# A 25th column of ones in the layer-3 grams gives x2's sum over d

## The edit

`bd` gets a 25th column for each of its rows, filled once at the head by VectorE with the block mask (ones on the diagonal blocks), so that the gram's 25th field is the plain sum of x2 over d. A gram matmul has 100 columns in place of 96, and a gram copy 400 elements in place of 384. The tile z2h and its 16 reductions on VectorE are gone. ScalarE's copy of z2 into `za` reads the 25th field of `gram`; the copy of the next batch's grams waits for it. In the last unit that copy comes after the gram copies. The contractions of a unit now wait for x2's copy, two units back, in place of the reduction.

```diff
-        bd = sb("bd", [P, 4 * NP, GRP, F])
-        gram = sb("gram", [P, F, 4 * SH])
+        bd = sb("bd", [P, 4 * NP, GRP, F + 1])
+        gram = sb("gram", [P, F + 1, 4 * SH])
-        z2h = sb("z2h", [P, NU * SH])
...
-                ins = nc.scalar.activation(bd[:, :, j, :], ps[:, x0t_bank(k), 0:4 * NP * F].rearrange("r (a f) -> r a f", f=F),
+                ins = nc.scalar.activation(bd[:, :, j, 0:F], ps[:, x0t_bank(k), 0:4 * NP * F].rearrange("r (a f) -> r a f", f=F),
...
                 if layers3:
                     act.wait_ge(z3_ready, layers3)
+                    act.wait_ge(z2_copied, layers3)
...
+            def copy_z2(b, k0, n):
+
+                act.wait_ge(gram_copied, 2 * (k0 + n))
+                if b == len(BATCHES):
+                    act.wait_ge(gram_copied_v, 1)
+                for p in range(2):
+                    ins = nc.scalar.activation(
+                        columns(za[H:P, :], k0, n)[:, p, :, :],
+                        gram[H * p:H * p + H, F, 0:2 * SH * n].rearrange("r (c s) -> r c s", s=SH), ACT.Copy)
+                ins.then_inc(z2_copied, 1)
...
-            copy_z(b, k0, n, 1)
             act.wait_ge(gram_ready, NU)
             nc.scalar.activation(*gram_half(NU - 1 - start_of, 0), ACT.Copy).then_inc(gram_copied, 1)
+            copy_z2(b, k0, n)
             copy_z3b(b, n)
...
-            def reduce_z2(u):
-
-                dve.wait_ge(x2_copied, u + 1)
-                nc.vector.tensor_reduce(z2h[:, SH * u:SH * u + SH].rearrange("r (g s) -> r g s", g=NG),
-                                        ps[:, X2B + u % 2, :].rearrange("r (g d s) -> r g s d", g=NG, d=D), AX_X, ALU.add
-                                        ).then_inc(z2_reduced, 1)
...
+            nc.vector.tensor_copy(bd[:, :, :, F], mask.unsqueeze(1).to_broadcast([P, 4 * NP, GRP])).then_inc(bd_ones, 1)
...
-                for u in range(NU - 1):
-                    if g == due(NC * u + NC - 1):
-                        reduce_z2(u)
...
-            reduce_z2(NU - 1)
             dve.wait_ge(gram_ready, NU)
             nc.vector.tensor_copy(*gram_half(NU - 1 - 2 * k0, 1)).then_inc(gram_copied_v, 1)
...
                 if q == 0 and u > 1:
-                    pe.wait_ge(z2_reduced, u - 1)
+                    pe.wait_ge(x2_copied, u - 1)
...
             def gram_of(u, g):
-                n = GRP * F
+                n = GRP * (F + 1)
...
             def grams(u):
                 pe.wait_ge(x2t_copied, u + 1)
                 pe.wait_ge(bd_built, u // 2 + 1)
+                pe.wait_ge(bd_ones, 1)
```

More of the change, by code:

```diff
@@ L211, in cin_tower @@
         x2_copied = sem("x2_copied")
-        z2_reduced = sem("z2_reduced")
+        bd_ones = sem("bd_ones")
         x0t_ready = sem("x0t_ready")
@@ L327, in gram_half @@
             return (gram[:, :, SH * ul:SH * ul + SH].rearrange("r f (g e j) -> r f e g j", e=2, j=GRP)[:, :, e, :, :],
-                    ps[:, M1 + e, 0:NP * GRP * F].rearrange("r (g j f) -> r f g j", g=NP, j=GRP))
+                    ps[:, M1 + e, 0:NP * GRP * (F + 1)].rearrange("r (g j f) -> r f g j", g=NP, j=GRP))
         def turned_half(k, h):
@@ L495, in copy_gram, with copy_z1 @@
                 ins.then_inc(gram_copied, 1)
-            def copy_z(b, k0, n, layer):
-                act.wait_ge(z2_reduced if layer else z1_reduced, 2 * (k0 + n))
-                z = z2h if layer else z1h
+            def copy_z1(b, k0, n):
+                act.wait_ge(z1_reduced, 2 * (k0 + n))
                 for p in range(2):
                     ins = nc.scalar.activation(
-                        columns(za[H * layer:H * layer + H, :], k0, n)[:, p, :, :],
-                        z[H * p:H * p + H, 2 * SH * k0:2 * SH * (k0 + n)].rearrange("r (c s) -> r c s", s=SH), ACT.Copy)
-                ins.then_inc(z2_copied if layer else z1_copied, 1)
+                        columns(za[0:H, :], k0, n)[:, p, :, :],
+                        z1h[H * p:H * p + H, 2 * SH * k0:2 * SH * (k0 + n)].rearrange("r (c s) -> r c s", s=SH), ACT.Copy)
+                ins.then_inc(z1_copied, 1)
+            def copy_z2(b, k0, n):
[7 more added lines that the diff above has]
+                ins.then_inc(z2_copied, 1)
             def copy_z3b(b, n):
@@ L585, in _ @@
                         copy_z3b(b, n)
-                        copy_z(b, k0, n, 0)
-                        copy_z(b, k0, n, 1)
+                        copy_z1(b, k0, n)
+                        copy_z2(b, k0, n)
                     if at in (base + 8, base + 10):
```

## The program it belongs to

```python
e = jnp.stack([tbl_0[ids[:, 0]], ..., tbl_23[ids[:, 23]]], axis=1)   # (1024, 24, 16)
Xk = e
for W in (W0, W1, W2):                                               # 64 outputs each
    Wr = W.reshape(24, Xk.shape[1], 64)
    Xk = jnp.einsum('bfd,bhd,fho->bod', e, Xk, Wr)
    outs.append(Xk.sum(axis=2))                                      # z1, z2, z3: sums over d
h = jnp.concatenate([z1, z2, z3, dense_ctx], axis=1)                 # (1024, 208)
h = jnp.maximum(h @ W_top1 + b_top1, 0.0)
h = jnp.maximum(h @ W_top2 + b_top2, 0.0)
y = h @ W_top3
```

## Where the time went without the edit

| | |
|---|---|
| time, median of three runs | 362.79 us |
| profiled execution: its own time, its span | 363.51 us, 361.7 us |
| TensorE matmuls busy | 341.9 us (95%) |
| VectorE busy | 289.7 us (80%) |
| ScalarE busy | 160.8 us (44%) |
| chain that ended last | PE 86%, DVE 6%, DMA 3%, issue 2%, ACT 2% |
| granted TensorE clock, mean; lowest of 40 slices | 0.991; 6 tenths in the slice from 108.5 to 117.5 us |

### Its profile

One profiled execution on the slowest core, in us unless ns is written; L12 is line 12 of the kernel. 1 busy time (PEld: TensorE's weight loads), 2 busy tenths in 40 slices (PEclk: granted clock), 3 DMA queues, 4 the chain that ended last, 5 costly groups with the idle time before them and its releaser, 6 DMA issues.

```text
span 361.7 us, 6913 instructions
## 1 busy us (share of the span) xinstructions
PE 341.9 (95%) x2673; PEld 152.1 (42%) x2673; DVE 289.7 (80%) x483; ACT 160.8 (44%) x261; POOL 179.3 (50%) x174
## 2 busy tenths in 40 slices
PE   2889999999977999999999999999999999999986
PEld 2852232343224354543234444553343443635436
DVE  3767899599796856889889776879889588879951
ACT  1057347447532654536443753446444643133221
POOL 5777777777777788777777787600000000000000
PEclk9999999999996999999999999999999999999999
DMA  5951796999899989853999669935897759900000
GB/s 125 164 107 14 181 232 157 240 246 247 197 245 236 243 192 250 237 170 70 235 257 259 166 151 260 234 93 133 229 254 223 186 164 247 243 0 2 3 0 2
DMA packets 38708, 62.33 MB, mean 172 GB/s; under 512 B 11744, under 2 KB 16732, under 8 KB 38676
## 3 DMA queue, kind: packets, MB, share of 16 engines
q1 hardware_dynamic: 32046, 58.62, 64.6%
q0 software_dynamic: 5440, 1.40, 3.5%
q10 hardware_dynamic: 1190, 1.88, 2.2%
HBM read 28.94 MB, written 1.48 MB: 84 GB/s over the span
## 4 chain that ended last, share of the span: by engine, by line
PE 86%; DVE 6%; DMA 3%; issue 2%; ACT 2%; ACTq 0%; DVEq 0%
PE ps L907 46%; PE ps L891 8%; PE ps L866 4%; PE ps L976 4%; PE ps L986 4%; PE ps L962 3%; PE ps L944 3%; DVE prod L680 3%; PE ps L847 2%; PE ps L935 2%; PE ps L895 2%; DMA ta<-in_tbl_dram 2%; PE ps L836 1%; PE ps L827 1%; PE ps L863 1%
## 5 line engine op out<-in xcount | busy, mean ns | idle before, releaser
L680 DVE TENSOR_TENSOR prod<-ta,tb 128x512 f32<-128x512 f32 x360 | 222.4, 691 | 1.0 <-PE ps L907 1.0
L398 POOL DMA_INDIRECT emb<-in_tbl_dram,ids_sb x170 | 179.1, 1053 | 54.0 <-issue 51.5
L907 PE MATMUL ps<-prod,w 128*64 128x512 f32 x768 | 189.9, 607 | 0.0
L907 PEld LDWEIGHTS ps<-prod,w 128*64 128x64 f32 x768 | 51.7, 137 | 95.7 <-issue 58.0
L438 ACT ACTIVATE sq<-ps 128x1024 f32<-128x1024 f32 x40 | 40.7, 1024 | 18.2 <-PE ps L866 14.3
L891 PE MATMUL ps<-sq,w 128*64 128x512 f32 x128 | 33.7, 604 | 0.0
L693 DVE TENSOR_REDUCE z2h<-ps 128x32 f32<-128x512 f32 x16 | 11.0, 689 | 23.0 <-ACT x L469 23.0
L432 ACT ACTIVATE xp<-ps 72x1024 bf16<-72x1024 bf16 x15 | 14.5, 1015 | 24.8 <-PE ps L847 22.5
L494 ACT ACTIVATE gram<-ps 128x384 f32<-128x384 f32 x30 | 13.1, 488 | 22.2 <-PE ps L944 22.1
L485 ACT ACTIVATE x2t<-ps 128x512 f32<-128x512 f32 x15 | 9.0, 599 | 28.8 <-PE ps L935 28.8
L866 PE MATMUL ps<-xp,sel 72*128 72x512 bf16 x64 | 19.2, 382 | 1.0 <-ACT xp L432 0.5
(11 more groups left out here) (88 smaller groups left out, 264.6 us busy)
## 6 DMA issues: line engine op xcount, KB each, us to landing
ta<-x1s SPq DMA_DIRECT2D x120, 256.0 KB, 4.9
tb<-x0d SPq DMA_DIRECT2D x45, 512.0 KB, 6.6
emb<-in_tbl_dram,ids_sb POOLq DMA_INDIRECT x170, 2.6
x0d<-x0c ACTq DMA_DIRECT2D x15, 96.0 KB
w<-in_W_slots_dram SPq DMA_DIRECT2D x2, 384.0 KB, 8.5
wt<-in_W_top_dram SPq DMA_DIRECT2D x1, 512.0 KB, 7.3
ta<-in_tbl_dram ACTq DMA_DIRECT2D x5, 78.1 KB
w<-in_W_tiles_dram SPq DMA_DIRECT2D x1, 384.0 KB, 9.8
```

Of the source, the lines that this page charges most:

```text
L398: pool.indirect_dma_start(emb[:, k % NEMB, f, :], None, t[f"tbl_{SLOTS[f]}"], bass.IndirectOffsetOnAxis(ap=ids_sb[:, F * k + f:F * k + f + ...
L680: nc.vector.tensor_tensor(prod[:, g % 2, j, cols], a0(i)[:, p, :] if u == 0 else ta[:, u % 2, i, cols], tb[:, u % 3, j, cols], ALU.mult).t ...
L907: ins = nc.tensor.matmul(ps[H * p:H * p + H, X2B + u % 2, :], w1[:, q, :], prod[:, g % 2, j, NH * p:NH * p + NH], start=q == 0, stop=q == ...
```

## On the chip

The edit hardly moved the run time (-0.46%).

The changed kernel takes 361.5 us (median of nine runs, 359.85 to 362.80) beside 363.2 us of the kernel before in the same session (nine runs, 361.82 to 364.45): ratio 0.9954, 95% interval 0.9937 to 0.9970. That is 1.7 us less, outside the noise and just short of half a per cent. The profiled execution spans 360.2 us, 1.5 us less than the 361.7 us of before, so the two traces can be set side by side event by event.

A forecast was written before the change was run, and what follows sets the result against it. TensorE, 95% busy, was taken to bound the kernel. Terms 0.95 + 0.5 + 1.3 + 0.2 - 0.5 gave about 2.4 us less, so 360.4 us; predicted 360.5 us, range 357.6 to 362.5 us.

The forecast's parts named there:

- the half per cent that it held likeliest: Whole kernel: faster by over 0.5%, chance 0.60; within 0.5% had 0.34, slower by over 0.5% had 0.06.
- most of what VectorE loses is free time: Whole kernel: of 11.0 us reductions and 23.0 us waits, only stretches where TensorE waits for VectorE can shorten the span.
- two runs of five contractions paced by products: At 191.79 and near 271 us: VectorE's 0.65 us per reduction comes back, 1.3 us together.
- the turn of a block near 110 us: Split at L652 comes about 0.95 us earlier, limited by ScalarE's cast of gathered rows; TensorE's 4.54 us wait shrinks.
- the counter-case of the forecast: Gathers and ScalarE hold the splits; 0.3 us of pauses returns, wider grams and copies cost 0.8 us: 363.3 us.
- the clock behind that wait: Turn behind the wait near 110 us: sparing its lowered clock returns up to about 2.5 us, counted as 0.5 us.
- small pauses near 78 us: Near 78 us: small pauses give perhaps 0.2 us.
- the wider grams: Grams of all units: 4 columns added to 96 cost under 0.04 us per unit, at most 0.6 us, counted 0.4 us.
- filling the ones at the head: Head of the kernel: the fill of ones adds about 0.1 us.
- the loss of the last reduction: Last unit: the reduction is hidden behind TensorE's grams, so its loss saves nothing.

## Looking back

### Why the prediction was right

The forecast was 360.5 us, about 2.4 us less by its sum; 1.7 us were measured, in its range and of its sign, and just short of the half per cent that it held likeliest (0.60). The main cause is the one it named: VectorE, relieved of 11.0 us of reductions, shortens the kernel only in the few stretches where TensorE waits for VectorE. With the reductions put back into the changed kernel the time was 1.0016 of the time before (0.9999 to 1.0032) where the change alone gave 0.9954 (0.9937 to 0.9970). The clock is not the cause: at a mean granted clock of 0.990 to 0.991 the changed kernel's six runs have a median of 361.71 us, and fifteen runs of the kernel before in the next session 363.26.

- **That most of what VectorE loses is free time: right.** 11.0 us of reductions and 23.0 us of waits went, and 1.7 us came out. "TensorE busy" does not show where the gain lay: five contractions counted as busy for 6.19 us where 4.46 us is the unhindered length. The Trainium skill, "Trainium Kernel Development and Optimization", section "Performance Expectations", calls matmul busy time a bad metric for how close a kernel is to roofline, because matmuls are pipelined. Here the same number hid waits as well, as the 6.19 us against 4.46 us show.
- **That two runs of five contractions paced by products give 1.3 us together: right, 1.15 us.** They went from 6.19 to 5.75 and from 5.84 to 5.39 us, and the contractions behind each gained a little more: over the first stretch the lead of the changed kernel grew from 0.43 to 1.03 us (starts 191.79 against 191.36, then the next grams in the chain at 201.03 against 200.00). Over the second it grew from 0.93 to 1.48 us. Through all seven profiles the first of the two took 6.18 to 6.30 us where the reductions were there and 5.75 to 5.80 where they were not, and moving them one group of products later left 6.28 us. Here the work counts: VectorE did not wait ahead of the reduction in this stretch (179.56 us), which took up 0.60 us of its list, and TensorE got back 0.60 and 0.55 us.
- **That the turn of a block near 110 us comes 0.95 us earlier, held by the gathered rows: right in kind, 0.61 us in size.** VectorE got 4.92 us ahead, but the rows landed at 103.40 us in place of 103.02, and the split began right behind their cast. TensorE's wait, forecast to shrink from 4.54 to 3.6 us, grew to 5.05 us, since TensorE came to it earlier too. The size is in part luck: over the five profiled kernels with all gathers the rows landed anywhere from 103.02 to 105.71 us, which is more than the 0.95 us at stake. That the rows swallowed the rest was shown: with half of that block's gathers left out, the turn started at 107.98 us in the changed kernel and at 110.52 us in the kernel before, 2.54 us apart, and the times were 0.9905 and 0.9991 of the time before. So the counter-case of the forecast, that gathers and not VectorE hold the splits, came true at this turn, and not in the two stretches above.
- **That the clock behind that wait might be spared, counted as 0.5 us: it was not.** In the profiled execution the turn took 1.92 us as before, and the five contractions behind it 6.07 against 6.20 us, with a granted clock of 0.76 from 108 to 122 us in both. The stretch gave 0.13 us; this was the largest miss of any one term. Over the runs the clock did not come back either: two of the changed kernel's nine had a mean granted clock of 0.995, and twelve of 27 of the kernel before in the next session 0.994 or 0.995.
- **That small pauses near 78 us give 0.2 us: right in size, but it could not add to the turn.** By 83 us TensorE was 1.18 us ahead (the matmuls at 83.62 started at 82.44 us). Most of that is a wait of 0.75 us at 73.77 us, behind rows of the third block that landed late in the kernel before; with the reductions put back it was absent too, and from 68.5 to 83 us that kernel was only 0.24 us slower than the changed one (14.23 against 13.99 us). Why those rows came earlier is open. At 110 us 0.61 of the 1.18 us was left: whatever is won ahead of a wait for rows is spent in that wait, so this term could not add to the sum.
- **That the wider grams cost 0.4 us: right, 0.45 us by the traces.** A unit's grams take 0.85 us in the chain against 0.82, for 15 units; the 0.36 us of the units behind the turn near 110 us last. The Trainium skill, "TensorEngine Tiling (Array Packing)", section "Available Configurations", lists four tiles for 64x64. The trace shows that the gram matmuls overlap, 32 instructions of 252 ns mean inside 0.92 us, but not how many tiles were at work. The 0.1 us forecast for filling the ones at the head cannot be seen: TensorE's first turn started at 23.52 us against 23.60, and from 23.52 to 24.08 us over seven profiles. No timed run isolates the cost of the wider grams: the kernel with neither reductions nor wider grams took 0.9967 (0.9941 to 0.9992), which overlaps the changed kernel's interval.
- **That the loss of the last reduction saves nothing: nearly.** 0.09 us came back, not from VectorE but from ScalarE, whose copy of z2 no longer stands ahead of its copy of the last grams.

The trace's account: 0.61 us at the turn, 1.15 us in the two stretches, 0.09 us at the end and 0.13 us in the contractions behind the turn, less 0.36 us for the wider grams after the turn and 0.20 us for one group of layer-3 matmuls that ran 3.05 in place of 2.85 us at 127 us (not explained). That makes 1.42 of the 1.5 us between the two spans.

Left open: how the 1.7 us of the medians divide between the turn and the two stretches. The stretches repeat to about 0.1 us from one profile to the next; the turn does not, because it hangs on when the rows land.

### What to carry to other kernels

Work taken off an engine is worth what it shortens in the stretches where the bounding engine waits for that engine; look for them by the length of equal groups of instructions, since a busy share can hide such waits. Where that engine runs without a pause, the bounding engine gets back about what the removed instruction took up from its start to the start of the next one (0.60 us here), and no wait that stood elsewhere. Ahead of a wait that two releasers share, count only the distance to the second one, and expect less where the second is a DMA whose landing varies. A lead won ahead of such a wait is spent in it.

### What the runs showed of the hardware

- The cast of one block's rows, which waited for them, began between 103.02 and 105.71 us in the five profiled kernels that gathered all of them, with a DMA share of 1.05 to 1.06 from 96 to 108 us in all five. In the four of them whose chain runs through the last of those gathers, it was issued at 95.49, 95.93, 96.46 and 97.59 us and took 7.66 to 8.19 us to land, so the casts differ more by when the gather was issued (2.10 us) than by how long it took (0.53 us); the median of a gather over the whole kernel before was 2.6 us. The two kernels without the reductions began this cast at 103.40 and 103.61 us, the three with them at 103.02, 104.68 and 105.71: no order with VectorE's lead.
- The lowered clock outlasts a wait, and can come after it: behind a wait of 2.52 us the turn ran at full clock, 1.08 us, and the next five contractions took 6.21 us at a granted clock of 0.86 from 110 to 120 us; behind 4.38 us the turn took 1.92 us and the contractions 4.93.
- The spread of the changed kernel's nine runs goes with the mean granted clock: the two runs at 0.995 took 359.85 and 360.29 us, the one at 0.986 took 362.80, and the six at 0.990 to 0.991 lay between.
